# A two-layer attention kernel on eight cores: head of the chain, row maxima and part transfers rearranged

## The edit

At the start: the first two tiles get statistics, scale and norm of their own (`first_pair`). The product with wvT_a uses banks 2, 3, 6, 7, and the wait for the last transpose copy stands after it. kvT holds 64 columns a pair, without the zero blocks. The products with woT_a are 64x64 each, on four quarters of the array, and wq_a comes in four transfers in the matching order. The products with wq_a have the output half outside. In `scale_and_shift` four tensor_scalar stand for one scalar_tensor_tensor in groups 2 and 3.

Around the keys: `rest(1)` runs on GpSimd, `keys(2)` stands ahead of `middle(1)`, `middle(2)` ahead of the last values, `rest(2)` ahead of `cosines(3)`; `sines(3)` and `rotated(3)` run within the steps, and `high(3)` at step 8. The maxima rows of block 0 leave on ScalarE's queue with a semaphore of their own.

In the maxima: diagonal tiles of query groups 0 and 1 have their mask added by matmuls of the identity with `hide_q`, and a plain maximum. The negated maximum is computed twice, transposed in float32 and split into two bf16 rows afterwards. The late tiles are in another order, and `due` counts the last tile of a block.

```diff
-    late = tiles_of(1, 1)[4:] + [t for u in range(2, UNITS) for j in (0, 1) for t in tiles_of(u, j)] + [
-        t for u in range(UNITS) for j in (2, 3) for t in tiles_of(u, j)]
+    late = tiles_of(1, 1)[4:] + [t for u in range(2, UNITS) for j in (0, 1) for t in tiles_of(u, j)] + [
+        t for t in tiles_of(0, 2) + tiles_of(1, 2)[:8] + tiles_of(0, 3) + tiles_of(1, 2)[8:] + tiles_of(1, 3)] + [
+        t for u in (2, 3) for j in (2, 3) for t in tiles_of(u, j)]
-    due = [sum(block_of(t) <= n for t in late) for n in range(1, len(BLOCKS))]
+    due = [1 + max(i for i, t in enumerate(late) if block_of(t) <= n) for n in range(1, len(BLOCKS))]
...
 # sync queue
-        rows_before = [(2, 0), (3, 0), (3, 1)]
+        rows_before = {(3, 0): 1, (3, 1): 2}
+        maxima_rows(3)
...
 # GpSimd
         low(0)
+        rest(1)
         low(1)
         cosines(2)
         sines(2)
         rotated(2)
+        rest(2)
         cosines(3)
-        rest(2)
-        sines(3)
         low(2)
-        rotated(3)
...
-            if s == 7:
+            if s == 2:
+                sines(3)
+            if s in (4, 6):
+                rotated(3, slice(s // 2 - 2, s // 2 - 1))
+            if s == 8:
                 rest(3)
...
 # ScalarE
         high(1)
+        keys(2)
         middle(1)
-        keys_queries(2)
+        queries(2)
...
         high(2)
-        values(3)
+        act.wait_ge(mx_done, MAX_INDEX["rows", 0] + 1)
+        for h in range(HG):
+            act.dma_start(qst[KROWS:SROWS, h, 0:QB], m_row[:, 0, h * OT:(h + 1) * OT]).then_inc(m_first, 16)
+        values(3, (0,))
+        middle(2)
+        values(3, (1,))
...
-            if s == 0:
-                middle(2)
-            if s == 7:
+            if s == 8:
                 high(3)
...
 # VectorE
+        def first_pair():
+            e = LN[1, 0]
+            dve.wait_ge(x_first, 16)
+            for j in range(2):
+                dve.bn_stats(st[:, e, j, :], x[:, j, :]).then_inc(stats, 1)
...
+            if ln == 3 and g >= 2:
+                for j in range(GT):
+                    last = dve.tensor_scalar(nb[:, e, j:j + 1], mv[:, e, j, 0:1], rs[:, e, j:j + 1], -1.0, ALU.mult, ALU.mult)
...
-                if c == j:
-                    keys = (a + 1) * P
+                keys = (a + 1) * P if c == j else GTOK
+                if c == j and j >= 2:
                     dve.tensor_tensor_reduce(...)
                 else:
-                    dve.tensor_reduce(to, bank, AX.X, ALU.max).then_inc(mx_done, 1)
+                    dve.tensor_reduce(to, bank[:, 0:keys], AX.X, ALU.max).then_inc(mx_done, 1)
             elif item[0] == "rows":
-                dve.tensor_copy(m_row[:, item[1], :], bank[0:2 * JA, 0:P // 2].bitcast(BF16)).then_inc(mx_done, 1)
+                dve.tensor_copy(m_high[:, :], bank[0:2 * JA, 0:P]).then_inc(high_ok, 1)
+                dve.scalar_tensor_tensor(m_row[:, n, :], m_high[:, :], take[:, 0:1], bank[0:2 * JA, 0:P],
+                                         ALU.mult, ALU.add).then_inc(mx_done, 1)
...
-            dve.tensor_reduce(nm[:, n, :], pm[:, n, :, :], AX.X, ALU.max, negate=True).then_inc(nm_ok, 1)
-            dve.tensor_copy(nmb[:, n, 0, :], nm[:, n, :]).then_inc(nm_ok, 1)
-            dve.tensor_tensor(nmb[:, n, 1, :], nm[:, n, :], nmb[:, n, 0, :], ALU.subtract).then_inc(nm_ok, 1)
+            dve.tensor_reduce(nm[:, n, :, :], pm[:, n, :, :].unsqueeze(1).to_broadcast([P, 2, JA, GROUPS]), AX.X, ALU.max,
+                              negate=True).then_inc(nm_ok, 1)
...
-        rest(1)
         after_ffn(3)
...
 # TensorE
-                                     kst[0:KROWS, u * HG + h, c * GTOK:c * GTOK + keys], start=True, stop=True)
+                                     kst[0:KROWS, u * HG + h, c * GTOK:c * GTOK + keys], start=True, stop=(c != j or j >= 2))
+                if c == j and j < 2:
+                    for h in range(HG):
+                        last = pe.matmul(ps[h * COLS:(h + 1) * COLS, bank, a * P:keys], ident_b[:, 0:OT], hide_q[:, :],
+                                         start=False, stop=True)
...
-            if n == 0:
-                pe.wait_ge(tr_sb, TR[1, GROUPS - 1] + 2)
             for c, k in ((1, 0), (1, 1), (0, 0), (0, 1)):
...
-            for r in range(4 * n, 4 * n + 4):
-                last = pe.matmul(ps[:, r // 2, (r % 2) * D:(r % 2 + 1) * D], kvT[:, r, :], woT_a[:, r, :], start=True, stop=True)
+            for i in (2 * n, 2 * n + 1):
+                for part, heads in enumerate(((0, 2), (3, 1))):
+                    for to, head in enumerate(heads):
+                        rows, r = slice(head % 2 * DKA, (head % 2 + 1) * DKA), 2 * i + head // 2
+                        last = pe.matmul(ps[to * DKA:(to + 1) * DKA, 2 * part + n, (i % 2) * D:(i % 2 + 1) * D],
+                                         kvT[rows, r, :], woT_a[rows, r, :], start=True, stop=True)
...
         for n in range(3):
+            keys_queries_values(3, (n,))
             for item in FIRST[0:4] if n == 0 else FIRST[2 + 2 * n:4 + 2 * n]:
                 bank_of_maxima(item)
-            keys_queries_values(3, (n,))
```

More of the change, by code:

```diff
@@ L185, in core_program @@
     pm = sb("pm", [P, len(BLOCKS), JA, GROUPS])
-    nm = sb("nm", [P, len(BLOCKS), JA])
-    nmb = sb("nmb", [P, len(BLOCKS), 2, JA], BF16)
+    nm = sb("nm", [P, len(BLOCKS), 2, JA])
+    m_high = sb("m_high", [2 * JA, P], BF16)
     m_row = sb("m_row", [2 * JA, len(BLOCKS), P], BF16)
+    take = sb("take", [2 * JA, 1])
     rec = sb("rec", [P, len(BLOCKS), QB // P, HG])
@@ L265, in core_program @@
     table_ok = sem("table_ok")
+    pair_var, pair_sd, pair_rs, pair_nb = (sem(n) for n in ("pair_var", "pair_sd", "pair_rs", "pair_nb"))
     tr_ok, tr_sb = sem("tr_ok"), sem("tr_sb")
@@ L300, in _ @@
         sp.dma_start(woT_a, io["woT_a"].rearrange("(c p) n -> p c n", p=P)).then_inc(wo_in, 16)
-        sp.dma_start(wq_a, io["wq_a"].rearrange("(c p) n -> p c n", p=P)).then_inc(wq_in, 16)
+        wq_heads = io["wq_a"].rearrange("(i k q) n -> k q i n", k=4, q=DKA)
+        for i, heads in enumerate(((0, 2), (3, 1))):
+            for half, head in enumerate(heads):
+                sp.dma_start(wq_a[half * DKA:(half + 1) * DKA, 4 * i:4 * i + 4, :], wq_heads[head]).then_inc(wq_in, 16)
         sp.dma_start(wqkvo[:, :, :, :], io["wqkvo"].rearrange("(c p) i n -> p c i n", p=P)).then_inc(layer_in, 16)
@@ L340, in _ @@
             sp.dma_start(xo[a * OT:(a + 1) * OT, :, :], own[:, a, :, :]).then_inc(own_in, 16)
-        for n in range(3, len(BLOCKS)):
+        for n in range(4, len(BLOCKS)):
             maxima_rows(n)
@@ L490, in keys_queries, with values @@
             last.then_inc(kq_used, 1)
-        def values(g):
+        def values(g, halves=range(2)):
             i = KQ_ITEMS * g
-            for half in range(2):
+            for half in halves:
                 act.wait_ge(kq_ok, i + 4 + half)
@@ L500, in high @@
         def high(g):
-            act.wait_ge(rot_ok, g + 1)
+            act.wait_ge(rot_ok, GROUPS + 1 if g == GROUPS - 1 else g + 1)
             if g >= 1:
@@ L518, in first_norm @@
                 act.wait_ge(tr_ok, TR[1, g - 2] + 2)
-            for j in range(GT):
+            for j in range(2 if g == 0 else 0, GT):
                 act.activation(xn1[:, g % 2, j, :], x[:, g * GT + j, :], ACT.Identity,
@@ L524, in _ @@
         act.activation(sd[:, CLOSE, 0:1], eps[:, :], ACT.Sqrt).then_inc(table_ok, 1)
+        e = LN[1, 0]
+        act.wait_ge(pair_var, 1)
+        act.activation(sd[:, e, 0:2], mv[:, e, 0:2, 1], ACT.Sqrt, bias=eps[:, 0:1]).then_inc(pair_sd, 1)
+        act.wait_ge(pair_nb, 1)
+        for j in range(2):
+            act.activation(xn1[:, 0, j, :], x[:, j, :], ACT.Identity,
+                           bias=nb[:, e, j:j + 1], scale=rs[:, e, j:j + 1]).then_inc(xn_ok, 1)
         for g in range(GROUPS):
-            deviation(LN[1, g])
+            deviation(LN[1, g], slice(2 if g == 0 else 0, GT))
             first_norm(g)
@@ L560, in _ @@
         turned_second(3)
-        keys_queries(0)
+        keys(0)
+        queries(0)
         turned_third(1)
@@ L565, in _ @@
         middle(0)
-        keys_queries(1)
+        keys(1)
+        queries(1)
         third_norm(2)
@@ L636, in first_statistics, with scale_and_shift @@
         def first_statistics(g):
[L637 to L640, removed]
+            tiles = range(2 if g == 0 else 0, GT)
             dve.wait_ge(x_in[g], 16)
-            for j in range(2 if g == 0 else 0, GT):
+            for j in tiles:
                 dve.bn_stats(st[:, LN[1, g], j, :], x[:, g * GT + j, :]).then_inc(stats, 1)
-            aggregate(LN[1, g], range(GT), LN[1, g] * GT)
-        def scale_and_shift(ln, g):
+            aggregate(LN[1, g], tiles, LN[1, g] * GT + tiles.start)
+        def first_pair():
+            e = LN[1, 0]
+            dve.wait_ge(x_first, 16)
+            for j in range(2):
+                dve.bn_stats(st[:, e, j, :], x[:, j, :]).then_inc(stats, 1)
```

(60 more changed lines are left out.)

64 lines of the change are left out of this document (38 added, 26 removed).

## What the kernel has to compute

```python
# x: (2, 2048, 256) float32; LN = layernorm without weights
x = x + linear_attention(LN(x))     # 16 heads of 64, no softmax: (q @ (k.T @ v)) / 8, then W_o
x = x + LN(x) @ W.T + pooled(LN(x)) @ disha
x = x + causal_softmax_attention(LN(x))   # 16 heads of 16, rotary positions, scores / 4, biases
x = x + LN(x) @ W.T + pooled(LN(x)) @ disha
```

## The kernel as it stood

| | before |
|---|---|
| median of 3 runs | 274.81 us (274.15 to 275.77) |
| the profiled execution's own time | 273.4 us |
| its span on the slowest core | 271.6 us |
| TensorE busy | 236.4 us (87%) |
| VectorE busy | 178.8 us (66%) |
| ScalarE busy | 133.0 us (49%) |
| GpSimd busy | 75.9 us (28%) |
| chain that ended last | TensorE 58%, VectorE 19%, ScalarE 8%, issue 5%, GpSimd 4%, DMA 3% |

### Profiler output for the unedited kernel

One profiled execution on the slowest core, in us unless ns is written; L12 is line 12 of the kernel. 1 busy time (PEld: TensorE's weight loads), 2 busy tenths in 40 slices (PEclk: granted clock), 3 DMA queues, 4 the chain that ended last, 5 costly groups with the idle time before them and its releaser, 6 DMA issues.

```text
span 271.6 us, 6355 instructions; the slowest of 8 cores (268.6 to 271.6 us)
## 1 busy us (share of the span) xinstructions
PE 236.4 (87%) x2417; PEld 158.1 (58%) x2417; DVE 178.8 (66%) x466; ACT 133.0 (49%) x218; POOL 75.9 (28%) x100
## 2 busy tenths in 40 slices
PE   0999999999999897798496989899999999889964
PEld 0896587888677564544153545465565555556543
DVE  3531330688647979858989799779899899043124
ACT  3683120033663554844326344466575676744640
POOL 4001000000041526749938323261222221210200
PEclk9999999999999999999777799799999999999989
DMA  5999920000001928503904661000000000000011
GB/s 160 271 306 353 329 95 1 19 0 2 1 0 32 207 52 197 93 0 84 208 3 110 148 114 27 4 2 2 3 3 2 3 4 2 1 2 1 2 39 39
DMA packets 21071, 19.86 MB, mean 73 GB/s; under 512 B 7986, under 2 KB 20018, under 8 KB 20914
## 3 DMA queue, kind: packets, MB, share of 16 engines
q1 hardware_dynamic: 21042, 19.46, 28.0%
HBM read 10.37 MB, written 0.52 MB: 40 GB/s over the span
## 4 chain that ended last, share of the span: by engine, by line
PE 58%; DVE 19%; ACT 8%; issue 5%; POOL 4%; DMA 3%; SPq 1%; POOLq 0%; DVEq 0%; ACTq 0%
PE ps L884 11%; PE ps L1002 10%; PE ps L959 9%; PE ps L1018 7%; DVE pm L719 7%; PE ps L1028 5%; PE ps L866 4%; PE ps L1044 3%; PE ps L1078 3%; DVE ps L716 2%; DMA qst<-hml 2%; ACT region_p L606 2%; PE ps L938 2%; DVE region_p L692 2%; ACT hml L504 1%
## 5 line engine op out<-in xcount | busy, mean ns | idle before, releaser
L606 ACT ACTIVATE region_p<-ps 128x1024 f32<-128x1024 f32 (+3 forms) x96 | 69.2, 773 | 53.9 <-PE ps L1002 53.6
L719 DVE TENSOR_REDUCE pm<-ps 128x1 f32<-128x512 f32 x96 | 62.6, 686 | 10.7 <-PE ps L959 9.5
L959 PE MATMUL ps<-region_k,qst 96*32 96x512 bf16 (+3 forms) x640 | 49.1, 368 | 12.7 <-DMA qst<-hml 5.8
L429 POOL TENSOR_TENSOR region_p<-region_p,seen 128x128 int32<-128x128 int32 x64 | 28.6, 456 | 87.1 <-ACT region_p L606 87.1
L1002 PE MATMUL ps<-qst,region_k 98*128 98x256 bf16 (+7 forms) x384 | 40.1, 248 | 1.9 <-ACT region_p L606 1.7
L1018 PE MATMUL ps<-region_p,vu 128*17 128x256 f32 (+7 forms) x768 | 40.7, 332 | 0.5 <-ACT region_p L606 0.4
L1002 PEld LDWEIGHTS ps<-qst,region_k 98*128 98x128 bf16 x384 | 30.3, 100 | 13.4 <-ACT region_p L606 6.1
L959 PEld LDWEIGHTS ps<-region_k,qst 96*32 96x32 bf16 x640 | 14.6, 96 | 31.9 <-DVE pm L716 16.5
L716 DVE CUSTOM_DVE_ANT_0 ps<-ps,masks 128x128 f32<-128x128 f32 (+1 forms) x64 | 31.0, 495 | 3.2 <-PE ps L959 2.9
L1018 PEld LDWEIGHTS ps<-region_p,vu 128*17 128x17 f32 x768 | 20.7, 100 | 16.8 <-issue 3.2
L381 POOL TENSOR_TENSOR region_p<-region_p,region_r 128x1024 f32<-128x1024 f32 x4 | 9.4, 2358 | 68.0 <-ACT region_p L488 68.0
(11 more groups left out here) (112 smaller groups left out, 285.1 us busy)
## 6 DMA issues: line engine op xcount, KB each, us to landing
region_k<-hml SPq DMA_DIRECT2D x24, 256.0 KB, 3.5
region_r<-in_rope SPq DMA_DIRECT2D x1, 2048.0 KB, 15.4
x<-in_x SPq DMA_DIRECT2D x3, 512.0 KB, 9.3
qst<-hml SPq DMA_DIRECT2D x24, 64.0 KB, 3.1
region_k<-in_wvT_a SPq DMA_DIRECT2D x1, 1024.0 KB, 14.6
region_k<-in_wkT_a SPq DMA_DIRECT2D x1, 1024.0 KB, 15.4
region_k<-in_woT_a SPq DMA_DIRECT2D x1, 1024.0 KB, 15.8
region_k<-in_wq_a SPq DMA_DIRECT2D x1, 1024.0 KB, 17.8
```

The costliest lines, as they stand in the source:

```text
L429: pool.tensor_tensor(tile, tile, seen[:, :].unsqueeze(1).to_broadcast([P, HG, OT]), ALU.mult).then_inc(hid_ok, 1)
L606: act.activation(prob[:, s % SLOTS_P, :, off:], ps[:, bank:bank + 2, :].rearrange("p b (h t) -> p (b h) t", t=QB)[:, :, off:], ACT.Exp, sc ...
L719: dve.tensor_reduce(to, bank, AX.X, ALU.max).then_inc(mx_done, 1)
L959: last = pe.matmul(ps[h * COLS:(h + 1) * COLS, bank, 0:keys], qst[0:KROWS, u * HG + h, (j * GT + a) * OT:(j * GT + a + 1) * OT], kst[0:KRO ...
```

## A guess before measuring

One TensorE-led chain bounds up to 70 us, the rotary path to 133 us, then TensorE and VectorE alternate. Savings 2.8 + 4.0 + 3.0 + 1.5 - 2.5 = 8.8 us give 266 us, likely 260 to 272.5.

## Measured

Faster: a run takes 4.2% less time than it did.

The changed kernel took 263.06 us (median of six executions, five of them at 262.5 to 264.3) against 274.80 us for the kernel before on the same chip: ratio 0.958, 95% interval 0.954 to 0.962. The profiled execution took 262.69 us, its span on the slowest core 260.8 us.

What follows compares the result with a forecast made beforehand.

Steps and rivals of the forecast that it cites:

- The rival: Set up for the experiments: VectorE sets the time of the steps, its 10.6 us less busy time the gain.
- Head: Start: first two tiles' statistics 0.9 us, wvT_a wait 0.6, woT_a products 1.0, m_sb copy 0.3; together 2.8 us saved.
- half: Start: woT_a products as sixteen quarter matmuls might take half of 3.72 us, or the same if only column halves overlap.
- Middle: Rotary path: four small tensor_scalar for nb save 3.0 us, keys 2 no longer behind group 1's middle terms 1.0.
- small nb instructions: Middle: two nb instructions on the chain, one taking 1.99 us beside GpSimd; four small tensor_scalar instead should save 3.0 us.
- keys 2 ahead of the middle terms: Middle: keys 2 no longer stand behind group 1's middle terms (1.27 us); 1.0 us saved after what else holds ScalarE.
- Waits for parts: Steps: TensorE waits 5.8 us for parts of groups 2 and 3; earlier low terms and later tiles save 3.0.
- Rows: Steps: VectorE loses 6.5 us of nmb subtractions, perhaps 1.5 us of it on the path after the new copies.
- Mask matmuls and GpSimd's added subtraction: Steps: mask matmuls put about 1.5 us back on TensorE, group 1's subtraction on GpSimd 1.0; 2.5 us lost.
- The feared way: Steps: GpSimd becomes the queue all wait for, group 3's transfers land later, 277 us; chance of slower 0.07.

## Looking back

### Why the prediction was right in sum and wrong in its parts

The forecast was 266 us (260 to 272.5); 263.1 us were measured. That the sum came near is in part luck: its largest term for the steps rested on a wait that was misread, and other terms missed in both directions.

The main cause of the gain, about 7 of the 11.7 us, is that TensorE no longer stands still between 132 and 148 us for work that GpSimd holds up, and so stays at full clock; the shorter head gives 3.9. Before, GpSimd's addition for group 3 (2.87 us) held VectorE's subtraction of 8 numbers a partition for 2.80 us, and TensorE waited 3.6 us for the PSUM bank that VectorE frees next; on the slowest core a second such hold cost 2.2 us. The two were followed there by 2.0 and 6.0 us of work at half clock. After, the granted clock is 1.00 from 128 to 168 us, and the lead grows from 1.9 us at the first scores to 8.9 us at the fourth block.

It took three parts of the change to get there. With the new form of the rows alone in the kernel before, the hold went, but TensorE waited 1.8 to 2.7 us for a mask behind the same GpSimd addition, the clock stayed low (0.62, 0.84 and 0.69 between 128 and 158 us), and only 2.7 us were gained. With the new rows but the old order of the queues and tiles, TensorE waited 1.65 us for that mask and 2.0 us for parts of group 3, and the kernel took 269.8 us. With only the old list of late tiles put back, it waited 2.8 to 3.7 us for parts of group 3 and no longer than 0.2 us for the mask, and the kernel took 265.7 us. What the addition in two halves (1.5 us each) is worth by itself was not measured.

The rival, that VectorE's smaller load (168.2 us busy in place of 178.8) is the gain by itself, is not borne out: with the masks alone put back VectorE is busy for 169.8 us on one core and 169.7 us on another, under the same instructions, and these cores took 265.1 and 258.5 us; the clock of the first fell for 20 us, that of the second for 3. The load still counts, as VectorE is the fuller engine between 128 and 168 us after the change; how much of the 7 us is its own is open.

Step by step:

- Head, 2.8 us forecast, 3.9 measured. The mis-sized term is the products with woT_a: 1.0 counted, but they fell from 3.72 to 1.96 us. Sixteen instructions took 3.72 us before; at that rate the 32 smaller ones would take 7.4 us one after another and 1.9 us four at a time. So the four quarters of the array work at the same time, the case that the forecast had as "half". The Trainium skill, TensorEngine Tiling (Array Packing), Key Properties, states that different tiles can load weights and multiply in parallel; this trace agrees. With the head put back the kernel took 267.9 us, 4.8 us more, on a chip that granted 0.82 to 0.87 of the clock between 87 and 102 us in that run; that is 2 to 2.7 us if TensorE sets the time there (an estimate: 15 us at that clock), so that 2 to 3 us of the head reach the end.
- Middle, 4.0 us forecast: small nb instructions 3.0, keys 2 ahead of the middle terms 1.0. The size of the nb instructions was right (1.99 and 2.10 us before, 0.58 each after). The step that failed is that all of it lies on the path to the end. VectorE's small sine product then runs into GpSimd's low terms of group 0 and takes 2.83 us instead of 0.41, and GpSimd, with group 1's subtraction added, starts group 2's cosines with a lead of 2.6 us (104.12 against 106.69). At the high terms of group 2 the lead is about 5 us on five cores and 3.6 us on the slowest, whose clock had fallen at 104 us; at the first scores it is 3.8 and 1.9 us, no more than the head gave; in both kernels the scores start 5.7 us after the rows of block 0 are sent.
- Waits for parts, 3.0 us forecast of 5.8. The step that failed is the reading of the wait: it was taken for transferred parts of groups 2 and 3, and it was VectorE, held by GpSimd, as the tile that ended it needs neither group. Its price was too small as well: the wait was taken at its own length, without the half clock behind it. It fell by 5.4 us on the slowest core, and with it went 4.0 us that were lost at half clock.
- Rows, 1.5 us forecast, on the ground that little of VectorE's old subtraction lies on the path. That step failed too: the subtraction was the wait of the item above. In the kernel before, the new rows alone save 2.7 us; in the changed kernel, the old ones cost 11.3 us (274.6 us), as the new order puts GpSimd's long subtraction of group 2 beside block 0's rows and TensorE then waits 5.3 us once; in the kernel before GpSimd stood idle there, and the cast and the subtraction took 0.17 us each. The Trainium skill, SBUF — State Buffer, Who interferes with whom, states that a VectorE instruction with two SBUF inputs contends with a GpSimd instruction that reads SBUF, that a cast in a two-port mode and a GpSimd instruction block each other for the whole instruction, and that reductions never contend on trn2. The trace agrees: 2.60 and 2.26 us beside GpSimd operations of 2.60 and 2.34, and the new forms, which read PSUM, take 0.28 and 0.34 beside one of 2.62.
- Mask matmuls and GpSimd's added subtraction, 2.5 us back. The 1.5 us for the masks did not come: with the masks back on VectorE, a core at nearly full clock (0.993) came to the output of block 6 at 226.95 us, against 226.67 on the same core with the mask matmuls. GpSimd's 1.0 us was not measured by itself.
- The feared way, GpSimd as the queue that all wait for and 277 us, did not come; with the old form of the rows under the new order something like it does come about (274.6 us), by way of VectorE, which GpSimd holds up.

Open: how much of the order's share belongs to the queues rather than to the list of late tiles, and whether the nb instructions are worth anything at the end.

### What to carry to other kernels

Check a wait that the profile names against the program: which tile ends it, what that tile needs, and what the weight load ahead of it waited for. Here a wait put down to a transfer was one for VectorE. Price a wait of TensorE with what follows it: look at the granted clock in the stretch behind the gap, not only at the gap. Before a queue is reordered, look which small VectorE instructions will then stand beside long GpSimd operations, and give those a form that reads PSUM or reduces. Parts of a change that each close a gap do not add up: any gap left open can take back more than that part seemed worth.

### What the runs showed of the hardware

Under the same instructions, with the masks put back, the clock fell for 20 us on one core and for 3 us on another of the same execution (265.1 and 258.5 us). Ahead of the fall on the first, TensorE had stood idle for 1.36 us at 119 us; the second had the same gap, of 1.41 us, and kept its clock there. In the changed kernel three of eight cores fell to half clock for one group of matmuls behind a gap of 1.62 us (3.42 to 3.54 us), and five did not behind a gap of the same length (1.99 us). On one of the chips the granted clock was 0.81 and 0.84 in two stretches of 15 us (30 to 45 and 87 to 102 us, core 2 of the kernel with the order put back), while TensorE was busy throughout. In the runs on other chips it was 1.00 there, save for two cores of one execution, which had 0.81 in both stretches.
